# Adding the rows of the next group, not of the second next, beside a group's experts

## The edit

In the experts of group g the kernel now adds the rows of group g + 1. The four windows take eight slots each, so rows are added in slots 0 to 31 of 48. The steps of `prepare` move into slots: k = 2 to 7 of group g + 1 at slots 32, 34, 36, 38, 41 and 43, and k = 8 and 9 of group g at its own slots 1 and 4. Ahead of the loop only the rows of group 0 are added, and k = 2 to 7 of group 0 follow one after the other. The statistics move from step 3 to step 2. There are 24 row buffers instead of 16. The list of group g + 2 is read at slot 16. The loads of x and of the list change places.

```diff
-    NROWS, NHOT, LEAD = 16, 8, 5
+    NROWS, NHOT, LEAD = 24, 8, 5
...
+        EACH = 8
+        READ_LIST = 2 * EACH
+        AHEAD = {4 * EACH: 2, 4 * EACH + 2: 3, 4 * EACH + 4: 4, 4 * EACH + 6: 5, 4 * EACH + 9: 6, 4 * EACH + 11: 7}
+        OWN = {1: 8, 4: 9}
...
         def chunks_until(g, slot):
-            each = SLOTS // TG
-            t, i = slot // each, slot % each
-            return min(chunks(g), CHUNKS * t + min(CHUNKS, -(-CHUNKS * (i + 1) // (each - 1))))
+            t, i = slot // EACH, slot % EACH
+            return min(chunks(g), CHUNKS * t + min(CHUNKS, -(-CHUNKS * (i + 1) // (EACH - 1))))
...
             for g in range(NG):
+                if g + 2 < NG:
+                    load_x(g + 2)
                 if g + 3 < NG:
                     load_list(g + 3)
-                if g + 2 < NG:
-                    load_x(g + 2)
                 store(g)
...   TensorE
                 def beside():
                     nonlocal slot, done
-                    until = chunks_until(g + 2, slot)
+                    until = chunks_until(g + 1, slot)
                     for c in range(done, until):
-                        add_rows(g + 2, c)
+                        add_rows(g + 1, c)
+                    if slot in AHEAD and g + 1 < NG:
+                        prepare(AHEAD[slot], g + 1)
+                    if slot in OWN:
+                        prepare(OWN[slot], g)
                     slot, done = slot + 1, until
...
-                    if g + 1 < NG:
-                        prepare(s, g + 1)
             for c in range(chunks(0)):
                 add_rows(0, c)
-            for c in range(chunks(1)):
-                add_rows(1, c)
-                if c % 7 == 6:
-                    prepare(c // 7, 0)
+            for k in AHEAD.values():
+                prepare(k, 0)
...   ScalarE: the same slots, counted after each z and twice after the z of a step that has o
...   VectorE, prepare
-                if k == 3:
+                if k == 2:
                     dve.wait_ge(sum_out, TG * g + nt)
                     for t in range(nt):
                         last = dve.bn_stats(stats[:, t, :], agg[:, par, t, :])
...
                     last.then_inc(var_ready, 1)
+                if k == 3:
                     dve.wait_ge(var_ready, g + 1)
                     dve.wait_ge(std_ready, g + 1)
...   VectorE, experts
-                    until = chunks_until(g + 2, slot)
-                    build_until(chunk0(g + 2) + until + LEAD)
-                    take_sums(g + 2, done, until)
-                    if slot == SLOTS // 2 and g + 3 < NG:
-                        read_list(g + 3)
+                    until = chunks_until(g + 1, slot)
+                    build_until(chunk0(g + 1) + until + LEAD)
+                    take_sums(g + 1, done, until)
+                    if slot == READ_LIST and g + 2 < NG:
+                        read_list(g + 2)
+                    if slot in AHEAD and g + 1 < NG:
+                        prepare(AHEAD[slot], g + 1)
+                    if slot in OWN:
+                        prepare(OWN[slot], g)
```

More of the change, by code:

```diff
@@ L1088, in stage_fused @@
         SLOTS = PER + 2 * EX
+        EACH = 8
+        READ_LIST = 2 * EACH
+        AHEAD = {4 * EACH: 2, 4 * EACH + 2: 3, 4 * EACH + 4: 4, 4 * EACH + 6: 5, 4 * EACH + 9: 6, 4 * EACH + 11: 7}
+        OWN = {1: 8, 4: 9}
+        assert TG * EACH <= min(AHEAD) and max(AHEAD) < SLOTS
         assert [u[0] for s in range(STEPS) for u in units(s)] == list(range(PER))
@@ L1304, in experts, with beside @@
                 w = nt * P
+                slot = 0
+                def beside():
+                    nonlocal slot
+                    if slot in AHEAD and g + 1 < NG:
+                        prepare(AHEAD[slot], g + 1)
+                    if slot in OWN:
+                        prepare(OWN[slot], g)
+                    slot += 1
                 for s in range(STEPS):
@@ L1321, in experts @@
                                        scale=col).then_inc(z_split, 1)
-                    if g + 1 < NG:
-                        prepare(s, g + 1)
+                        beside()
+                    if s >= 2:
+                        for i in range(2):
+                            beside()
             for n, (_, (hi, lo)) in enumerate(pieces):
@@ L1327, in scalar @@
                 act.copy(hi, raw_piece[:, n % RAWS, :, :]).then_inc(piece_hi, 1)
-            for k in range(STEPS):
+            for k in AHEAD.values():
                 prepare(k, 0)
```

## The computation

```python
x = x + gnn(layernorm(x), ...)      # messages of 200000 edges, summed by destination
def ffn(x):                         # x: [12500, 256] after a layer norm
    feat = x
    w = softmax(feat @ Wr + br)                                  # gate over 8 experts
    h = relu(bn(einsum('bfd,edh->bfeh', x, W1) + b1, ...))       # 256 -> 256, each expert
    h = relu(bn(einsum('bfeh,ehk->bfek', h, W2) + b2, ...))      # 256 -> 256
    y = einsum('bfeh,ehd->bfed', h, Wo) + bo                     # 256 -> 256
    return einsum('bfed,fe->bfd', y, w)
x = x + ffn(layernorm(x))
# in gnn: out = segment_sum(edge_val[:, None] * h[edge_col], edge_row, N)
```

## The kernel as it stood

| | |
|---|---|
| median of 3 executions | 3387.58 us (3383.66 to 3392.11) |
| profiled execution | 3387.51 us, span 3385.4 us |
| busy | PE 2775.0 us (82%), DVE 2200.4 (65%), POOL 1989.7 (59%), ACT 1501.6 (44%) |
| busy in the stretch 1000 to 1100 us | PE 100.00, PEld 87.38, DVE 62.12, ACT 50.86, POOL 75.12 us; granted clock 1.00 |
| busy in the stretch 840 to 880 us | PE 31.83, DVE 13.34, ACT 2.75, POOL 30.45 of 40 us; granted clock 0.63 |
| chain that ended last | PE 74%, of it L1185 (experts) 49%, L1194 (rows) 22% |
| ScalarE passes of a layer's output | L1319 770 ns, L1320 763 ns |
| VectorE's h_lo of a layer's output | L1452 682 ns |

### One profiled run, no edit

The page is one execution under the profiler, slowest core; times in us unless marked ns, Lnnn a source line. Parts: engine busy times, 40 slices in busy tenths (PEclk is TensorE's granted clock), DMA queues, the critical chain, the costliest instruction groups (busy, mean ns, idle before and its releaser), DMA issues.

```text
span 3385.4 us, 44071 instructions
## 1 busy us (share of the span) xinstructions
PE 2775.0 (82%) x14531; PEld 2373.4 (70%) x14531; DVE 2200.4 (65%) x5436; ACT 1501.6 (44%) x2112; POOL 1989.7 (59%) x1978
## 2 busy tenths in 40 slices
PE   0000235747899999999999999999999999999999
PEld 0000124523588888888888888888888888888888
DVE  7999887633366665666656666656666566666555
ACT  2333134300245444454545454444545454544466
POOL 0000477857777666666666666666666666676600
PEclk9999999866799999999999999999999999999999
DMA  5000472354333333333333333333333333343300
GB/s 191 0 0 8 144 212 76 106 148 137 109 107 111 111 109 109 109 95 110 109 110 109 98 103 112 110 107 110 94 111 108 110 109 97 104 113 106 100 9 10
DMA packets 229709, 341.18 MB, mean 101 GB/s; under 512 B 116229, under 2 KB 161153, under 8 KB 229364
## 3 DMA queue, kind: packets, MB, share of 16 engines
q0 software_dynamic: 94080, 239.39, 24.7%
q1 hardware_dynamic: 135409, 98.97, 10.0%
HBM read 281.98 MB, written 56.02 MB: 100 GB/s over the span
## 4 chain that ended last, share of the span: by engine, by line
PE 74%; POOL 2%; DMA 2%; issue 1%; DVE 0%; ACT 0%; SPq 0%; ACTq 0%; DVEq 0%
PE z L1185 32%; PE acc L1194 22%; PE o L1185 17%; POOL row L1176 2%; DMA row<-node_table,idx 2%; PE tr L1229 1%; PE misc L1217 1%; PE misc L1229 1%; PE misc L1215 1%; PE tr L1207 1%; PE misc L1223 0%; DMA listed<-window_lists 0%; SPq L1127 0%; ACT h_hi L1320 0%; DVE edge L1341 0%
## 5 line engine op out<-in xcount | busy, mean ns | idle before, releaser
L1176 POOL DMA_INDIRECT row<-node_table,idx x1764 | 1732.6, 982 | 791.3 <-PE acc L1194 418.4
L1194 PE MATMUL acc<-row,hot 128*128 128x256 f32 x3528 | 989.2, 395 | 81.6 <-DMA row<-node_table,idx 39.8
L1452 DVE TENSOR_TENSOR h_lo<-act_f,h_hi 128x512 fp32r<-128x512 f32 (+1 forms) x800 | 545.9, 682 | 769.4 <-ACT h_hi L1320 769.4
L1319 ACT ACTIVATE act_f<-z,vec_cols 128x512 f32<-128x512 f32 (+1 forms) x800 | 615.8, 770 | 865.0 <-PE z L1185 865.0
L1194 PEld LDWEIGHTS acc<-row,hot 128*128 128x128 f32 x3528 | 664.5, 197 | 231.0 <-DVE hot L1361 74.8
L1320 ACT ACTIVATE h_hi<-z,vec_cols 128x512 fp32r<-128x512 f32 (+1 forms) x800 | 610.4, 763 | 0.0
L1361 DVE TENSOR_SCALAR hot<-cols,rel,edge 128x128 f32<-128x128 f32 x1764 | 547.7, 343 | 69.5 <-PE acc L1194 68.9
L1185 PE MATMUL o<-wo_hi,h_hi 128*128 128x256 f32 x1568 | 506.6, 323 | 0.9 <-DVE y L1464 0.8
L1185 PE MATMUL o<-wo_lo,h_hi 128*128 128x256 f32 x1568 | 442.9, 282 | 0.0
L1185 PE MATMUL o<-wo_hi,h_lo 128*128 128x256 f32 x1568 | 442.1, 282 | 0.0
L1464 DVE SCALAR_TENSOR_TENSOR y<-o,gate,y 128x256 f32<-128x256 f32 x784 | 341.3, 478 | 99.0 <-PE o L1185 93.1
(11 more groups left out here) (171 smaller groups left out, 2890.0 us busy)
## 6 DMA issues: line engine op xcount, KB each, us to landing
row<-node_table,idx POOLq DMA_INDIRECT x1764, 2.8
ln_x<-in_x_dram SPq DMA_DIRECT2D x24, 512.0 KB, 5.2
node_base<-ln_x SPq DMA_DIRECT2D x24, 512.0 KB, 5.9
node_table<-table_rows SPq DMA_DIRECT2D x24, 512.0 KB, 3.2
agg<-node_base SPq DMA_DIRECT2D x24, 512.0 KB, 4.9
out_dram<-y SPq DMA_DIRECT2D x24, 512.0 KB
window_lists<-zeros SPq DMA_DIRECT2D x23, 512.0 KB
listed<-window_lists SPq DMA_DIRECT2D x98, 108.0 KB, 3.5
```

The costliest lines, as they stand in the source:

```text
L1176: pool.indirect_dma_start(row[:, n % NROWS, :], None, T.table[0:T.N, :], bass.IndirectOffsetOnAxis(ap=idx[:, g % 2, c:c + 1], axis=0)) \
L1194: pe.matmul(acc[:, :], hot[:, n % NHOT, :], row[:, n % NROWS, :], start=(c % CHUNKS == 0), stop=(c % CHUNKS == CHUNKS - 1)).then_inc(added, 1)
L1319: act.activation(act_f[:, b, 0:w], z[b][:, 0:w], ACT.Relu, bias=shift, scale=col)
L1452: dve.tensor_tensor(h_lo[layer - 1][:, e % 2, m, 0:w], act_f[:, n % NZ, 0:w], h_hi[layer - 1][:, e % 2, m, 0:w].bitcast(F32), ALU.subtract) \
```

## Timing with the edit

Slower: a run takes 1.7% more time than it did.

The changed kernel takes 3444.18 us (median of 4, 3442.05 to 3446.26) against 3386.69 us: 57.5 us more, a ratio of 1.0168 (1.015 to 1.0186).

The account below looks back on a forecast made before the run. The prediction took TensorE to bound the kernel from 908 us on, and gathers before that. It summed 3387.6 - 73 (opening) + 32 (moved chunks) + 90 (two waits) = 3437 us, took 3434, range 3345 to 3452.

Parts of the forecast that it names:

- TensorE bounds the kernel from the experts on: From 908 us on, TensorE sets the time; before that the gathers of the first 144 chunks do, from 726 to 908 us.
- The experts start 73 us earlier: Opening: 72 chunks leave it, 91 us, but group 0's norm, turn and gate stand exposed, 16 to 18 us.
- 72 chunks beside experts cost about 32 us: Beside experts two chunks take 1.02 us, so the moved chunks cost up to 37 us of TensorE, probably nearer 32.
- A wait of 2 us before the turn: Slots 32 to 36: VectorE finishes the normalisation near 7.7 us, TensorE wants it at 5.6; a new wait of 2 us.
- A wait of 1.8 us before slot 46: From slot 43: table load of 1.28 us, gate and addition done near 4.7 us; TensorE wants the bank at 2.9.
- About 90 us, which nothing gives back.: Experts: the two waits, of 2 and 1.8 us, over 24 groups make about 90 us, not recovered.
- GpSimd keeps up: Gathers beside experts: 72 need about 90 us of a group's 105, and 24 buffers bridge slots without rows.
- The other side: VectorE and ScalarE early enough at slots 34 and 43, waits nearly vanish: about 3350 us; faster by over 0.3% had 0.29.

## Looking back

### Why the prediction was right

The change made the kernel 57.5 us slower because two short waits of TensorE in each of 24 groups cost 80 us and a fall of its clock behind the second one 22 us more, while the shorter opening, less the rows that moved, gives back about 49. The first wait stands before the turn (the transposes of the normalised rows), the second before the last two slots of experts, number 46 and 47. Shown: with the turn shifted by one slot and the gate by two, and all else of the change kept, the kernel took 3350 us, 34 less than before the change and 92 less than the changed kernel.

- **TensorE bounds the kernel from the experts on.** Right. It was busy for 1000.00 of 1000 us in the steady part before the change, and every microsecond of waiting came through to the end.
- **The experts start 73 us earlier.** The direction is right, the size 80: measured from the landing of the list, the opening went from 194.7 to 115.1 us. The prediction took off 91 us for 72 gathers and added 16 to 18 for the norm, turn and gate that now stand exposed; these took 12.6 us in the trace, and since the opening before also had a tail behind its last gather, they lengthen it by 11.
- **72 chunks beside experts cost about 32 us.** Right: three chunks take 1.29 to 1.30 us in the changed kernel, 0.43 each, 31 us in all.
- **A wait of 2 us before the turn, since statistics and normalisation sit two slots apart and the slots last only 1.4 us.** The mechanism is right: VectorE worked without a pause from the statistics to the end of the normalisation. The size was too large. The prediction's terms, 2.4 us until VectorE gets to slot 32 and then 1.6 + 0.6 + 0.7 + 0.9 + 1.8 us of work, make 8.0 and not the 7.7 that it states. Measured were 2.3 and 4.7 us, 7.0 in all, against the 5.6 at which TensorE wants the result. The steps were summed by their means, but they overlap: four normalisations took 1.38 us, not 4 x 0.41, and four statistics 1.40. TensorE lost 1.4 us a group. With the turn one slot later that wait was gone, and the kernel took 49 us less.
- **A wait of 1.8 us before slot 46, since the gate with its table load delays the additions that free the bank.** Right: 2.0 us, and 0.5 once the gate comes behind the additions; that shift alone made the kernel 59 us faster.
- **"About 90 us, which nothing gives back."** The waits are 80 us. The term that is missing is the clock: in 15 of 23 full groups TensorE was granted 1.2 instead of 2.4 GHz for 3 to 4 us behind the second wait, 1.5 us a time, 22 us. In all 102 us, not 90. That 3434 came within 10 us of 3444 is in part luck: the waits were priced 10 us too high and the opening 7 us too long, and both stood against the 22 us that the sum did not have.
- **GpSimd keeps up.** Right: TensorE never waited for a gather in the steady part, and GpSimd idled longer than before (908 against 791 us over the kernel).
- **The other side, 3350 us with the shorter opening kept and the two waits nearly gone,** did not happen, but it was priced well: 3349.93 us with the two shifts.

The budget: -80 + 31 + 80 + 22 + about 2 for the two gate steps of group 0, which now stand among its experts, is 55, against the 57.5 us measured. In the two profiled executions, counted from the landing of the last stage's first list, the difference is 59 us; that list landed 4 us earlier in the changed kernel's, in stages that the change leaves alone. The rest of 2 to 4 us was not looked into; 0.1 us a group, as the rows cost with both steps shifted, would be of that size.

The gains of the two shifts alone, 49 and 59 us, make 108, more than the 92 of both together. Each removes the fall of the clock in most or all groups, and it can be removed only once: 32 + 16 = 48, 36 + 22 = 58, and together 32 + 36 + 22 = 90.

The Trainium skill, page "ScalarE: Activation LUTs", section "What ACT_TABLE_LOAD costs", gives about 1283 ns for a table load and about 1380 ns of drain beside it. The load's length agrees here (1283 ns); no such drain shows, as the exponential starts 0.01 us after the load ends and the load 0.02 us after the pass before it. In the kernel before, the load that comes with the square root of the norm ran from 1046.71 to 1047.99 us, while its activation started only at 1052.73 us, when its input was there: the load did not wait for the input, and it costs nothing where ScalarE would stand still anyway.

### What to carry to other kernels

When work that filled the gaps between dependent steps moves away, the distance between those steps shrinks even if their slot numbers look fair: count it in microseconds of the engine that will wait, and put it against the in-order work of the engine that must deliver. A step that waits for another engine (here for the exponential behind a table load) belongs behind the work that frees a buffer of the bounding engine, not ahead of it; moving three entries of a table by one or two slots was worth 92 us here. A cost paid once per group outweighs a gain paid once per kernel quickly: 80 us at the start were lost to 3.4 us of waiting in each of 24 groups.

### What the runs showed of the hardware

A wait of 2 us can cost more than its length. Behind waits of 1.4 and 2.0 us in a group, the granted clock fell to 1.2 GHz in 15 of 23 groups; with only the second wait in 4 of 23 (the kernel with the turn shifted); with 1.4 and 0.5 us, or 0.5 us alone (the gate shifted, and both), in none. A fall cost 1.5 us. Under both of the first two conditions the same waits were followed by a fall in some groups and not in others, so whether it comes isn't set by the length of the last wait alone; what else sets it was not tested. The Trainium skill, page "TensorE: Matmul & The Clock Gate", section "HAM oscillation — how this bites in real kernels", describes such a return to the low clock behind waits for DMA of 3 to 5 us; here waits for VectorE of 2.0 us were enough, in an engine that was busy for 971 of 1000 us.
